# Output projection of batch 0 inside the last two groups of the softplus attention, with normalisations, weight splitting and the experts' combination moved beside it

## The chip, the core and the metric

The kernel runs on one core of a Trainium2 chip. Its time is the device time of one execution, in microseconds (us). Six processors matter. TensorE (PE in the profile) multiplies matrices; its weight loads are PEld. VectorE is DVE, ScalarE is ACT, GpSimd is POOL, and SyncE (SP) issues most transfers. Each works through its own queue in order, and they meet only at semaphores. The execution that was profiled took 1162.45 us, of which 1160.7 us is the span from the first to the last instruction; the median of three timed executions is 1160.43 us (1157.72 to 1162.77).

## The reference, cut to what matters

Two layers over 2 x 1024 tokens of width 256, in float32. Layer 0 has softplus attention and a mixture of eight experts, layer 1 softmax attention and a plain feed-forward part.

```python
h = tok(x, W0, W1)
h = h + attn0(layernorm(h), w_qkv, w_proj, b_proj)     # softplus attention
h = h + experts(layernorm(h), router_w, gate_up_w, down_w, ...)
h = h + attn1(layernorm(h), Wq, Wk, Wv, Wo)            # softmax attention
h = h + mlp(layernorm(h), w1, b1, w2, b2)
# attn0, 16 heads of 16 columns, one batch at a time:
scores = einsum('bhqd,bhkd->bhqk', q, k) * 16 ** -0.5
p = softplus(scores) ** 2 * causal
out = (p / (p.sum(-1) + 1e-9)) @ v
return einsum('btc,oc->bto', out, w_proj) + b_proj
# experts: two of eight experts per token
out = sum over the two of (a_e @ down_e.T + down_b_e) * weight_e
```

## The kernel before, in words

The residual stream `h` stays on chip as 16 tiles of 128 tokens by 256 columns; tiles 0 to 7 are batch 0 and 8 to 15 batch 1. The program is a row of stages, and each stage is one `nc.Block`: inside a block every engine has its own list of instructions, written by hand in the order in which it runs, and no engine enters the next block before all have left the one before.

`embed_phase` gathers token rows, multiplies them by `w1_tok`, and prepares the feed-forward weights (sign and transposition, `W_BLOCKS`). `qkv_phase` normalises `h` (`ln_vector`: moments, standard deviation by a ScalarE square root, rows `xn` by VectorE; then TensorE transposes them, ScalarE copies them out and VectorE makes the low parts), splits the weights into a high and a low part (L477, L441), and makes q, k and v. q and k are cut in three bf16 parts by ScalarE, VectorE and GpSimd (L464, L428, L448, L450), sent to DRAM and loaded back as `stacks`. For each of the eight units of q and k a batch has, `remainders` is VectorE's share.

`softplus_attention` works on eight groups of four heads, four groups for a batch. A group is 18 units (`units`) of up to 1024 score columns. A unit passes TensorE (`pe_scores`, L568 and L572), VectorE (cap, L741), ScalarE (Exp and Ln, L723 and L725), VectorE (maximum, L751) and GpSimd (square, L777), and then TensorE multiplies by the values (`pe_values`, L597), five units behind. Three pairs of PSUM banks turn, so TensorE may start the scores of unit s when the maximum of unit s-3 is done. Twice a group the sums leave through ScalarE (`oT`, L605), four transpositions into bank 7 (L612), ScalarE (`o_sb`, L732, which counts `o_taken`), and GpSimd with a VectorE reciprocal (L772, L755, L781) into `attn`. The tail of a group overlaps the head of the next.

`proj_phase` transposes `attn` in four chunks of four tiles (L817), copies them out (L838), multiplies by `wproj` (L826), and VectorE adds each tile to `h` (L848) and takes its statistics (L853). `experts_phase` normalises all 16 tiles, routes, runs 39 slots of tokens, and writes rows to DRAM. When all are written SyncE issues 16 transfers that bring them back, 8 for each batch, and a second block adds them: batch 0 by VectorE (L1294, statistics L1299), batch 1 by ScalarE (L1307) and GpSimd (L1315, L1319). Layer 1 repeats `qkv_phase`, has `softmax_attention`, `proj_phase` and then `mlp_phase`, which normalises batch 0, begins with its first hidden blocks, and normalises batch 1 beside them.

## Time and profile before

| | |
|---|---|
| timed, median of 3 | 1160.43 us |
| profiled execution | 1162.45 us, span 1160.7 us |
| mean granted TensorE clock | 0.859 |
| embedding, first qkv stage | to 59, to 118 us |
| softplus attention | 118 to 478 us |
| projection, experts, combination | to 498, to 664, to 691 us |
| second qkv stage | 691 to 751 us |
| softmax attention, projection, feed-forward | to 1057, to 1078, to 1160.7 us |

How to read it: over the span PE is busy 78%, DVE 70%, ACT 57%, POOL 44%. These are averages over stages with different limits; what an edit is worth shows only in the stage in which it stands and at the boundary behind it. In the page's line of slices the softplus attention shows VectorE at 9 tenths from slice 5 to 15, and TensorE at 6 or 7.

### The profile page before, as it was taken

To read this page: it belongs to the slowest core of one execution; us is meant where nothing else is said; L and a number is where in the kernel's file an instruction comes from. 1 tells how busy PE (TensorE), PEld (TensorE's weight loads), DVE (VectorE), ACT (ScalarE), POOL (GpSimd) and SP (SyncE) were. 2 spreads that over 40 slices of the span, in tenths; PEclk is the share of its full clock that TensorE was granted. 3 is DMA by queue.
4 is the path that set the end of the run, shared out by engine and by line. 5 is a ranking of instruction groups with operands and counts; after the bars stand their busy time and mean duration, and the time that the engine had idled before them with its cause. 6 is when DMAs were issued, how large, how long until landed. Compare 5 with 4: busy or idle time off the path is not lost. (4 is left out here: it accounts for less than half of the span.)

```text
span 1160.7 us, 17619 instructions
## 1 busy us (share of the span) xinstructions
PE 901.3 (78%) x5479; PEld 505.4 (44%) x5479; DVE 815.1 (70%) x1442; ACT 658.1 (57%) x869; POOL 509.8 (44%) x433
## 2 busy tenths in 40 slices
PE   5978667767677676764999807878999899988598
PEld 4856222222222222562666506624444344436487
DVE  0562899999999999466777666288777677723744
ACT  2544888988988988321333233305555455573664
POOL 5055788888888888203666455540000000000400
PEclk9979677787977777775999957859999999999899
DMA  5326830340440000083222242670343124000001
GB/s 202 117 74 198 110 55 1 55 55 0 54 54 0 0 1 1 1 297 138 82 88 87 65 145 97 188 98 2 56 56 56 22 37 56 2 2 1 1 23 51
DMA packets 46314, 76.19 MB, mean 66 GB/s; under 512 B 7648, under 2 KB 28384, under 8 KB 45856
## 3 DMA queue, kind: packets, MB, share of 16 engines
q1 hardware_dynamic: 41216, 60.80, 24.2%
q0 software_dynamic: 5024, 14.42, 4.0%
q8 instruction: 44, 0.72, 0.3%
q14 instruction: 30, 0.25, 0.1%
HBM read 53.11 MB, written 21.89 MB: 65 GB/s over the span
## 5 line engine op out<-in xcount | busy, mean ns | idle before, releaser
L568 PE MATMUL ps<-stacks 96*128 96x512 bf16 (+7 forms) x768 | 222.8, 368 | 111.1 <-DVE soft_probs L751 95.7
L777 POOL TENSOR_TENSOR soft_probs<-soft_probs 128x1024 f32<-128x1024 f32 x144 | 272.3, 1893 | 52.7 <-DVE soft_probs L751 52.4
L1476 DVE TENSOR_REDUCE mx<-ps 128x1 f32<-128x512 f32 (+3 forms) x384 | 183.9, 547 | 63.0 <-PE ps L1412 54.9
L1459 ACT ACTIVATE probs<-ps 128x1024 f32<-128x1024 f32 (+2 forms) x160 | 148.2, 938 | 124.4 <-PE ps L572 93.6
L741 DVE TENSOR_SCALAR soft<-ps 128x1024 f32<-128x1024 f32 x144 | 174.1, 1210 | 16.8 <-PE ps L572 13.9
L568 PEld LDWEIGHTS ps<-stacks 96*128 96x128 bf16 (+1 forms) x768 | 74.0, 105 | 250.0 <-DVE soft_probs L751 180.6
L751 DVE TENSOR_TENSOR soft_probs<-ps,soft 128x1024 f32<-128x1024 f32 x144 | 175.6, 1220 | 6.5 <-ACT soft L725 5.6
L723 ACT ACTIVATE soft<-soft 128x1024 f32<-128x1024 f32 x144 | 151.9, 1055 | 30.2 <-DVE soft L741 26.4
L725 ACT ACTIVATE soft<-soft 128x1024 f32<-128x1024 f32 x144 | 152.2, 1057 | 4.6
L1409 PE MATMUL ps<-stacks 96*128 96x512 bf16 (+3 forms) x384 | 116.6, 355 | 16.1 <-DVE mx L1476 10.4
L597 PE MATMUL ps<-soft_probs,vg 128*32 128x512 f32 (+3 forms) x768 | 109.4, 669 | 15.1 <-ACT oT L605 10.5
L572 PE MATMUL ps<-mask_kq,identb 128*128 128x128 bf16 x512 | 106.8, 239 | 0.0
L558 POOL COPY vg<-v_attn 128x512 f32<-128x512 f32 (+1 forms) x16 | 9.6, 611 | 200.7 <-PE ps L597 200.6
L1244 PE MATMUL ps<-ew,ffn_xT 128*128 x156 | 75.9, 610 | 0.6 <-issue 0.6
L1409 PEld LDWEIGHTS ps<-stacks 96*128 96x128 bf16 x384 | 37.1, 100 | 82.8 <-DVE mx L1476 64.0
L597 PE MATMUL ps<-probs,vg 128*32 128x512 f32 (+3 forms) x768 | 71.7, 492 | 0.0
L1585 POOL TENSOR_TENSOR h<-h,b_sb 128x256 f32 x16 | 14.1, 919 | 114.5 <-DVE mlp_xn L357 114.5
L887 PE MATMUL ps<-qkv_x,qkv_w 128*128 128x512 f32 x192 | 55.6, 443 | 10.8 <-DVE rest L428 7.5
L1174 ACT ACTIVATE ffn_xT<-ffn_xT 128x256 f32<-128x256 f32 x39 | 16.3, 418 | 81.2 <-DVE ffn_xT L1118 81.2
L1412 PE MATMUL ps<-mask_qk,identb 128*128 128x128 bf16 x256 | 56.9, 233 | 0.0
L1011 POOL DMA_INDIRECT y_rows<-ffn_xn,sidx x39 | 38.4, 986 | 41.6 <-DVE ffn_xn L1140 41.3
L572 PEld LDWEIGHTS ps<-mask_kq,identb 128*128 128x128 bf16 x512 | 55.2, 108 | 2.0
(203 smaller groups left out, 1406.1 us busy)
## 6 DMA issues: line engine op xcount, KB each, us to landing
stacks<-qk_parts SPq DMA_DIRECT2D x192, 128.0 KB, 5.9
qk_parts<-splits SPq DMA_DIRECT2D x32, 384.0 KB, 2.7
ew<-in_expert_w SPq DMA_DIRECT2D x8, 768.0 KB, 10.1
eb<-in_expert_b SPq DMA_DIRECT2D x1, 3072.0 KB, 20.3
raw_w<-in_w SPq DMA_DIRECT2D x2, 1024.0 KB, 9.8
x_rows<-ffn_xn SPq DMA_DIRECT2D x2, 1024.0 KB, 5.4
ffn_xT<-y_rows SPq DMA_DIRECT2D x8, 256.0 KB, 5.6
ew<-y_rows SPq DMA_DIRECT2D x8, 256.0 KB, 5.9
```

Source lines behind the costliest of these rows:

```text
L568: last = nc.tensor.matmul(ps[:, first_bank + bank, col:col + cols], stack[0:rows_, 1, j, i * P:(i + 1) * P], stack[0:rows_, 0, j, q0:q0 + ...
L572: last = nc.tensor.matmul(ps[:, first_bank + bank, col:col + P], identb[:], mask_kq[:], start=False, stop=True)
L597: last = nc.tensor.matmul(ps[32 * j:32 * j + 32, bank, 512 - cols:512], vg[:, i, j, :], prob(u)[:, half, col:col + cols], start=(i == 0), ...
L723: nc.scalar.activation(x, x, ACT.Exp).then_inc(e_done, 1)
L725: nc.scalar.activation(x, x, ACT.Ln, bias=1.0).then_inc(ln_done, 1)
L741: nc.vector.tensor_scalar(units.filled(soft[:, ring(i, s)], s), sc(i, s), CAP, None, ALU.min).then_inc(cap_done, 1)
L751: nc.vector.tensor_tensor(pr, sc(i, v), x, ALU.max).then_inc(mx_done, 1)
L777: nc.gpsimd.tensor_tensor(pr, pr, pr, ALU.mult).then_inc(sq_done, 1)
L1244: last = nc.tensor.matmul(ps[:, s % 2, :], sx[:, s % 2, k, :], ew[:, bass.ds(e, 1), k * 512:(k + 1) * 512], start=(k == 0), stop=(k == KC ...
L1409: scores = nc.tensor.matmul(ps[:, bank, 0:keys], stacks[0:KR, i, 0, j, t * P:(t + 1) * P], stacks[0:KR, i, 1, j, k0:k0 + keys], start=True ...
L1459: nc.scalar.activation(units.filled(probs[:, s % NP], s), units.filled(ps[:, 2 * (s % 2):2 * (s % 2) + 2, :], s), ACT.Exp).then_inc(p_done, 1)
L1476: nc.vector.reduce_max(dst, ps[:, MAX_BANKS[w % 3], 0:keys], AX.X).then_inc(am_done, 1)
```

## The change

The rows `xn`, until now a buffer of each stage, become one buffer `xn_all` that the attention stages use for other things meanwhile; so do the split weights (`wq_hl`). With that:

- **Early projection.** In groups 6 and 7 of the softplus attention, at the four places of `EARLY` (group, step), TensorE transposes two tiles of `attn` of batch 0 into bank 7, ScalarE copies them one step later, TensorE multiplies them by `wproj` two steps later into the same bank, and VectorE adds the result to two tiles of `h` three steps later. Eight statistics of batch 0 follow at the end of group 7. `proj_phase` of layer 0 does chunks 2 and 3 alone.
- **Normalisations.** Both batches' rows for the first qkv stage are made at the end of the embedding; batch 0's for the experts and for `mlp_phase` inside `proj_phase`; batch 0's for layer 1 at the end of the experts.
- **Combination.** One block instead of two. SyncE issues batch 0's 8 transfers, VectorE adds them at once. Batch 1's 8 transfers are issued at the start of the second qkv stage, into the third of the `stacks`, and VectorE adds them between its eight `remainders` of batch 0; TensorE and ScalarE alternate there between units of q, k and tiles of v.
- **Weights.** GpSimd alone splits them: layer 0's in the embedding, layer 1's beside `proj_phase` of layer 0.

```diff
@@ embed_phase
+                    pool.wait_ge(w_in["qkv0"], 1 + 16)
+                    weight_parts(pool, 0)
...
+                        if t % TB == TB - 1:
+                            ln_moments(dve, t // TB, t // TB)
+                    for b in range(B):
+                        ln_rows(dve, b, b)
...
+                    ln_deviation(act, 0, 0)
                     act.wait_ge(alpha_ps, 1 + 1)
                     nc.scalar.activation(alpha2[:], ps[:, 0, 0:D], ACT.Copy).then_inc(alpha_row, 1)
                     for n in range(len(W_BLOCKS) // 4):
+                        if n == 2:
+                            ln_deviation(act, 1, 1)
@@ helpers
+        def weight_parts(pool, layer):
+            nc.gpsimd.tensor_copy(wq_hl[0][:], wqkv_sb[layer][:]).then_inc(wq_hi, 1)
+            pool.wait_ge(wq_hi, 1 + layer + 1)
+            nc.gpsimd.tensor_tensor(wq_hl[1][:], wqkv_sb[layer][:], wq_hl[0][:].bitcast(F32),
+                                    ALU.subtract).then_inc(wq_lo, 1)
+        def add_rows(dve, t, rows_):
+            dve.wait_ge(back[t // 2], 32)
+            for k in range(2):
+                if k:
+                    dve.wait_ge(comb_done, 1 + 2 * t + 1)
+                nc.vector.scalar_tensor_tensor(h[:, t, :], rows_[:, t % TB, k, :], gap[:, 2 + k, t:t + 1], h[:, t, :],
+                                               ALU.mult, ALU.add).then_inc(comb_done, 1)
@@ qkv_phase, vector
-                    ln_vector(dve, n0, 0, xn)
                     ln_low_parts(dve, n0, x_hl, 0)
-                    ln_vector(dve, n0 + 1, 1, xn, known=(layer == 0))
-                    remainders(0)
+                    if layer == 0:
+                        remainders(0)
+                    else:
+                        for u in range(NF):
+                            remainders(0, [u])
+                            add_rows(dve, TB + u, rows_back)
+                            if u >= 1:
+                                row_moments(dve, TB + u - 1)
+                        row_moments(dve, NT - 1)
+                        ln_moments(dve, n0 + 1, 1)
+                        ln_rows(dve, n0 + 1, 1)
                     ln_low_parts(dve, n0 + 1, x_hl, 1)
@@ qkv_phase, sync
+                    if layer:
+                        load_rows_back(sp, 1, rows_back)
@@ softplus_attention
+        EARLY = ((NG - 2, 13), (NG - 1, 0), (NG - 1, 13), (NG - 1, 17))
...
+                        for r in early(it, s, 0):
+                            if r == 0:
+                                pe.wait_ge(w_in["rest"], 1 + 16 * 8)
+                                pe.wait_ge(attn_done, 1 + QC * NG // B)
+
+                            pe.wait_ge(o_taken, 1 + QC * it + (1 if s > 12 else -1))
+                            pe.wait_ge(ep_done, 1 + r)
...
+                        for r in early(it, s, 2):
+                            pe.wait_ge(ep_copy, 1 + r + 1)
...
+                        for r in early(it, s, 1):
+                            act.wait_ge(ep_T, 1 + r + 1)
+                            act.wait_ge(ep_ps, 1 + r)
+                            nc.scalar.activation(rowsT_e[:].rearrange("p k t r -> p (k t r)"), ps[:, 7, :],
+                                                 ACT.Copy).then_inc(ep_copy, 1)
...
+                        for r in early(it, s, 3):
+                            dve.wait_ge(ep_ps, 1 + r + 1)
+                            dve.wait_ge(res_bias, 1 + 2 * (r + 1))
+                            nc.vector.tensor_tensor(h[:, 2 * r:2 * r + 2, :], h[:, 2 * r:2 * r + 2, :],
+                                                    ps[:, 7, :].rearrange("p (t d) -> p t d", t=2),
+                                                    ALU.add).then_inc(ep_done, 1)
@@ proj_phase
+                        if n == (first if layer == 0 else NQ - 1):
+                            ln_deviation(act, 4 * layer + 2, 0)
...
+                    if layer == 0:
+                        ln_moments(dve, 2, 0)
+                    for t in range(4 * first, NT + 1):
...
+                        if t == TB + 1 and layer:
+                            ln_moments(dve, 4 * layer + 2, 0)
+                        if t == (TB + 4 if layer else TB):
+                            ln_rows(dve, 4 * layer + 2, 0)
```

TensorE, group 6, scores of units 14, 15 and 16 (`stacks`), values of unit 9 (`vg` 32x256). Before:

```order
L597 MATMUL ps<-soft_probs,vg 32x512 x3
L568 MATMUL ps<-stacks 128x512 [waits mx_done]
L568 MATMUL ps<-stacks 128x512
L597 MATMUL ps<-soft_probs,vg 32x256 [waits sq_done]
L597 MATMUL ps<-soft_probs,vg 32x256 x3
L568 MATMUL ps<-stacks 128x512 [waits mx_done]
L568 MATMUL ps<-stacks 128x512
L568 MATMUL ps<-stacks 128x512 [waits mx_done]
```

The same place after; `v_attn` is `attn`, `rowsT_e` holds its transposed tiles:

```order
L645 MATMUL ps<-soft_probs,vg 32x512 x3
L780 MATMUL ps<-ident,v_attn 128x128 [waits o_taken,ep_done,attn_done,w_in_rest]
L780 MATMUL ps<-ident,v_attn 128x128 x3
L616 MATMUL ps<-stacks 128x512 [waits mx_done]
L616 MATMUL ps<-stacks 128x512
L645 MATMUL ps<-soft_probs,vg 32x256 [waits sq_done]
L645 MATMUL ps<-soft_probs,vg 32x256 x3
L616 MATMUL ps<-stacks 128x512 [waits mx_done]
L616 MATMUL ps<-stacks 128x512
L787 MATMUL ps<-wproj_sb,rowsT_e 128x256 [waits ep_copy]
L787 MATMUL ps<-wproj_sb,rowsT_e 128x256 x3
L616 MATMUL ps<-stacks 128x512 [waits mx_done]
```

Ahead of unit 14's scores stands a wait for `o_taken` and four transpositions, ahead of unit 16's a wait for ScalarE's copy and four products.

TensorE where group 7 begins: its units 1, 2 and 3, and the values of group 6's unit 15, after the change:

```order
L616 MATMUL ps<-stacks 128x128
L620 MATMUL ps<-mask_kq,identb 128x128
L787 MATMUL ps<-wproj_sb,rowsT_e 128x256 [waits ep_copy]
L787 MATMUL ps<-wproj_sb,rowsT_e 128x256 x3
L645 MATMUL ps<-soft_probs,vg 32x512 [waits sq_done]
L645 MATMUL ps<-soft_probs,vg 32x512 x3
L616 MATMUL ps<-stacks 128x384 [waits mx_done]
```

Before, the values stood directly behind unit 2's scores; now both they and unit 3's scores stand behind the products.

VectorE in the second qkv stage, batch 0. Before (`L340` is batch 1's statistics, `L428` the eight remainders):

```order
L382 TENSOR_TENSOR qkv_x<-ps,qkv_x 128x512 [waits xT_done] x4
L340 BN_STATS stats<-h 128x6 x8
L345 BN_AGGR mv<-stats 128x2 [waits st_done,xn_done]
L345 BN_AGGR mv<-stats 128x2 [waits st_done] x7
L350 RECIPROCAL rsd<-sd 128x8 [waits sd_done]
L357 TENSOR_SCALAR xn<-h,mv,rsd 128x256 [waits xn_T,rsd_done]
L357 TENSOR_SCALAR xn<-h,mv,rsd 128x256 x7
L428 SCALAR_TENSOR_TENSOR rest<-ps,splits 128x512 [waits qk_lo,qk_hi] x8
```

After, one round of eight (here `stacks` is the buffer that batch 1's rows came back into):

```order
L463 SCALAR_TENSOR_TENSOR rest<-ps,splits 128x512 [waits qk_lo,qk_hi]
L430 SCALAR_TENSOR_TENSOR h<-stacks,gap,h 128x256 [waits back5]
L430 SCALAR_TENSOR_TENSOR h<-stacks,gap,h 128x256 [waits comb_done]
L435 BN_STATS stats<-h 128x6 [waits comb_done]
```

The remainders come one by one with two additions and a statistic between; the normalisation of batch 1 stands behind all eight.

## Rows read from the trace of the kernel before

**Rows 1.** One stretch: us; PE, PEld, DVE, ACT, POOL busy (count); granted clock; DMA
```profile
423.00:453.00 30.00, 20.79 (x137) 7.73 (x130) 28.32 (x26) 27.87 (x29) 25.46 (x17) 0.78 0.00 1
```

**Rows 2.** Timeline of group 6, units 14 to 16 (start, duration, instruction)
```profile
411.87 0.60 PE L568 MATMUL ps<-stacks 96*128 96x512 bf16 x2 [0.77 <-DVE soft_probs L751]
...
412.77 0.58 ACT L732 ACTIVATE o_sb<-ps 128x512 f32<-128x512 f32 x1
...
414.03 1.21 DVE L741 TENSOR_SCALAR soft<-ps 128x1024 f32<-128x1024 f32 x1
...
416.37 1.06 ACT L725 ACTIVATE soft<-soft 128x1024 f32<-128x1024 f32 x1
...
416.69 0.61 PE L568 MATMUL ps<-stacks 96*128 96x512 bf16 x1 [1.92 <-DVE soft_probs L751]
...
417.63 0.31 PE L572 MATMUL ps<-mask_kq,identb 128*128 128x128 bf16 x1
...
418.92 1.21 DVE L741 TENSOR_SCALAR soft<-ps 128x1024 f32<-128x1024 f32 x1
```

**Rows 3.** Timeline, head of group 7, and its unit 12
```profile
426.83 1.07 PE L597 MATMUL ps<-soft_probs,vg 128*32 128x512 f32 x8
...
428.13 1.06 ACT L725 ACTIVATE soft<-soft 128x1024 f32<-128x1024 f32 x1
...
430.37 1.22 DVE L741 TENSOR_SCALAR soft<-ps 128x1024 f32<-128x1024 f32 x1
...
453.17 1.23 DVE L741 TENSOR_SCALAR soft<-ps 128x1024 f32<-128x1024 f32 x1 [1.05 <-PE ps L572]
```

**Rows 4.** Timeline, end of group 7
```profile
471.85 1.94 PE L597 MATMUL ps<-soft_probs,vg 128*32 128x512 f32 x8 [2.56 <-POOL soft_probs L777]
```

**Rows 5.** Timeline of layer 0's projection and the experts' first scores
```profile
481.13 3.62 PE L826 MATMUL ps<-wproj_sb,attnT 128*128 128x256 f32 x16
482.27 0.42 DVE L848 TENSOR_TENSOR h<-h,ps 128x256 f32<-128x256 f32 x1 [5.43 <-PE ps L826]
...
497.24 0.75 DVE L853 BATCH_NORM_STATS2 stats<-h 128x6 f32<-128x256 f32 x2
...
506.76 9.31 PE L1197 MATMUL ps<-rw_sb,ffn_xT 128*128 128x8 f32 x64
```

**Rows 6.** Timeline of the first qkv stage's start, and its second transpositions
```profile
58.88 1.28 ACT L366 ACT_TABLE_LOAD   x1 [0.27 <-PEq L163]
...
60.75 5.82 DVE L357 TENSOR_SCALAR xn<-h,mv,rsd 128x256 f32<-128x256 f32 x8
61.94 3.51 POOL L441 TENSOR_TENSOR qkv_w<-wqkv_sb,qkv_w 128x1536 fp32r<-128x1536 f32 x1 [29.89 <-ACT qkv_w L477]
...
62.19 1.97 PE L391 MATMUL ps<-ident,xn 128*128 128x128 f32 x8 [4.58 <-DVE xn L357]
...
70.06 12.19 PE L887 MATMUL ps<-qkv_x,qkv_w 128*128 128x512 f32 x40 [1.46 <-issue]
...
84.24 1.91 PE L391 MATMUL ps<-ident,xn 128*128 128x128 f32 x16
```

**Rows 7.** Timeline of the combination and the second qkv stage
```profile
666.77 0.89 SPq L975 DMA_DIRECT2D ffn_xT<-y_rows  x2
...
676.38 2.80 DVE L1294 SCALAR_TENSOR_TENSOR h<-ffn_xT,gap,h 128x256 f32<-128x256 f32 x4 [12.45 <-PEq L1282]
...
702.31 4.75 PE L887 MATMUL ps<-qkv_x,qkv_w 128*128 128x512 f32 x12 [1.46 <-issue]
...
727.42 10.75 PE L887 MATMUL ps<-qkv_x,qkv_w 128*128 128x512 f32 x42
```

**Rows 8.** Source view of L1294: duration in ns, least, median, most
```profile
L1294 DVE SCALAR_TENSOR_TENSOR h<-ffn_xT,gap,h x16: 483/716/1021, 676.4 to 688.7; 128x256 f32<-128x256 f32 x16
```

**Rows 9.** Timeline of the feed-forward stage's start
```profile
1081.29 3.46 PE L391 MATMUL ps<-ident,mlp_xn 128*128 128x128 f32 x16 [4.71 <-DVE mlp_xn L357]
...
1088.30 0.78 ACT L1596 ACTIVATE hid<-ps,b_sb,alpha 128x512 f32<-128x512 f32 x1
```

More of the change, by code:

```diff
@@ L498, in qk, with v @@
                                      KC).then_inc(qk_ps, 1)
[L500 to L501 removed]
+                    def v(b, tiles=range(TB)):
+                        for t in tiles:
                             pe.wait_ge(v_done, 1 + max(TB * (m0 + b) + t - 1, 0))
```

327 lines of the change are left out of this document (161 added, 166 removed).

## The prediction

> **What bounds the kernel now.** I read the line of slices first, since the change touches five stages with different limits. VectorE stands at 9 tenths through the softplus attention, so there an instruction added to VectorE lengthens the time by itself. The view by window then puts a number on it: in 30 us of the last group VectorE is busy 28.32 us, ScalarE 27.87, GpSimd 25.46 and TensorE 20.79, at a granted clock of 0.78, so the stretch lies partly at 1.2 and partly at 2.4 GHz [rows 1]. TensorE has 9 us to spare in it, but only in pieces between waits, and its queue is in order. So I read the timeline at the four places where work is put in [rows 2 to 4], and then at the boundaries where work is taken out: the projection [rows 5], the start of either qkv stage [rows 6, 7] and the feed-forward stage [rows 9].
>
> All sums are against the profiled execution, 1162.45 us. The median of the runs is 1160.43, 2.0 lower, and the forecast is given on that scale.
>
> **A. Early projection, cost in the softplus stage.** One place holds four transpositions, a ScalarE copy, four products and a VectorE addition. The four products cost 1.81 us at 2.4 GHz, since eight of that form (16 entries) take 3.62 [rows 5], and twice that at 1.2 GHz. Four transpositions of 128 columns in float32 are 0.98 or 0.48 us: eight took 1.97 in one row and sixteen 1.91 in another [rows 6]. The ScalarE copy is 0.58 [rows 2], 0.65 with the signal. The addition of 512 columns from PSUM is not in the trace; one of 256 takes 0.42 [rows 5] and a capping of 1024 takes 1.21 [rows 2], so 0.42 to 1.21, and I take 0.69, a third of the way (the slope per column is about 1 ns).
>
> Place (6,13). TensorE began unit 14's scores at 411.87 [rows 2]. Now it first waits for the copy `o_sb`, which ends at 413.35, and transposes: the scores end at 413.35 + 0.48 to 0.98 + 0.60 = 414.4 to 414.9, where VectorE capped that unit at 414.03. That is some 0.9 late. Everything behind runs late by it, and there comes the second wait: ScalarE's copy stands behind unit 14's Ln, which ended at 417.43. TensorE multiplies from 418.1 for 1.8 to 3.6 us, and only then makes unit 16's scores, 1.25 us from 416.69 to 417.94 before, perhaps 0.85 at full clock. They end at 420.7 to 422.9; the cap was at 418.92 [rows 2]. So 1.7 to 3.9 us more. With the addition: 3.3 to 5.5, taken 4.2.
>
> Place (7,0). The transpositions cost 0.5 to 0.9. The products wait for the copy behind unit 1's Ln (end 429.19), and behind them stand the values of unit 15, 1.07 us (1.94 at the lower clock [rows 4]) and unit 3's scores, where the values had started at 426.83 and the cap at 430.37 [rows 3]: 429.8 + 1.8 to 3.6 + 1.1 to 1.9 + 0.85 = 433.6 to 436.4, which is 3.2 to 6.1 late. With the rest 4.5 to 7.5, taken 5.8, as cold TensorE is likely after such a wait.
>
> Place (7,13) is as the first; VectorE already idles 1.05 us close by [rows 3], so 3.5 to 5.6, taken 4.4. Place (7,17) is the group's tail: its products push the last values, which already waited 2.56 us for GpSimd [rows 4]: 0.9 to 2.7, taken 1.5. GpSimd's part and the statistics lie in the waits of the tail. Sum of the four +15.9 (12.2 to 21.3). The lower bound, if TensorE's slack hides all waits, is the four additions, +2.8.
>
> **Saved behind it.** The projection of layer 0 spans from its first product at 481.13 to its last statistic, which ends at 497.99 [rows 5]; 16 tiles in 16.9 us, 1.05 each, at VectorE's pace. Eight tiles less are 8.4, but batch 0's eight rows `xn` go in: of eight rows in 5.82 us one was stuck beside GpSimd's 3.51 [rows 6], which leaves 0.33 each for the other seven, 2.7 for eight. Half of that hides beside TensorE's chunks, and GpSimd's splitting of weights may block one row again (0.5): −8.4 + 1.4 + 0.5 = −6.5. The experts' scores started 8.8 us after that last statistic (506.76 − 497.99 [rows 5]); with batch 0's rows ready, its half of the statistics and rows, about 2.6, is gone from ahead of its transpositions. A in all: +15.9 − 6.5 − 2.6 = +6.8, with bounds −6.3 and +12.2.
>
> **B. Embedding and first qkv stage.** Moved ahead of the boundary are the ScalarE table load, 1.28 us [rows 6], the square root and the weight copies behind it: the block ends 3.0 later (1.3 to 4). Behind it the rows no longer stand on the path: eight took 5.82 us from 60.75, one of them stuck beside GpSimd's subtraction of 3.51, and the first product was at 70.06 [rows 6]. Transposing can start with the stage; taking out the statistics, the rows and their share of the wait leaves the first product at 67.6, so −2.5 (−4.3 to −1.5).
>
> **C. Combination and second qkv stage.** Batch 0's additions began at 676.38, 9.6 us after the first transfer was issued at 666.77; the instruction waited 12.45 us for the end of a block [rows 7]. Without the block and with 8 transfers in place of 16 they begin at about 672.9. A tile is two additions and a statistic: 2 × 0.52 + 0.38 = 1.42 us (0.52 is near the fastest, 483 ns [rows 8]; two statistics take 0.75 [rows 5]), 11.4 for eight, so that the last ends at 684.3; before it began at 688.7 [rows 8] and ended at 689.3. Beside GpSimd's additions the median was 716 and the worst 1021 ns [rows 8]. These GpSimd additions are gone. From the last addition's end to the first product it was 13.0 us (702.31 − 689.3 [rows 7]); of these 1.7 were the wait for batch 1's part, up to the stage's start at 691, and one more I count for work at the boundary that batch 1 no longer brings. So the first product comes at 684.3 + 10.3 = 694.6, 8 earlier. But the stretch from there to the second batch's first product, 25.1 us before (to 727.42 [rows 7]), is no longer TensorE's alone. Eight rounds of a remainder, two additions and a statistic are 0.65 (512 columns from PSUM, by half of a capping's 1.21 [rows 2] and some overhead) + 2 × 0.52 to 0.72 + 0.38 = 2.1 to 2.5, and they are paced by ScalarE, GpSimd and TensorE alternately; batch 1's aggregation, square root, rows and low parts stand behind the last. I put a round at 2.5 and the train behind it at 12: 694.6 + 20 + 12 = 726.6, and a cold TensorE at its start (the first 12 products took 4.75 [rows 7]) makes it 727. Value 0, −3 to +4. Here what was saved is spent again: VectorE's work for batch 1 moved behind batch 0's, not beside it.
>
> The Trainium skill (page "SBUF — State Buffer", section "Who interferes with whom") says that VectorE and GpSimd share a port pair under an exclusive lock, so that an instruction of VectorE with two SBUF inputs and one of GpSimd that reads SBUF exclude each other. This case's rows bear that out in part: a row of `xn` ran on beside the 3.51 us subtraction [rows 6], and the additions spread from 483 to 1021 ns [rows 8]. By that rule the additions of a round would be serial with GpSimd's two instructions of a unit, and a round would become longer than 2.5; it speaks against the change and is what the third rival prices from rows.
>
> **D. Before the feed-forward stage.** Batch 0's rows of `mlp_xn` are made inside the projection of layer 1, which ends 2.3 later for them; the sixteen transpositions, which waited 4.71 us for VectorE's rows at 1081.29 [rows 9], then run at once, and the first gelu at 1088.30 [rows 9] comes at 1085.2 to 1087.6: −1.9 (−3.1 to −0.7).
>
> **Sum.** +6.8 − 2.5 + 0 − 1.9 = +2.4: 1164.8 profiled, 1163 on the median's scale. With the ends of A from 3 to 10, the likeliest case alone is 1157 to 1168.
>
> **Rivals.**
> *The waits are hidden (0.27).* TensorE has slack of 9 us in 30 [rows 1], and scores are made some units ahead; a transposition may fall in a wait for VectorE that was there anyway (1.92 us before unit 16's scores [rows 2]), and then only the additions and about 2 us count: A = 5 − 9.1 = −4, and the sum −4 − 2.5 + 0 − 1.9 = −8.4, 1152. Against it: cap and scores follow each other within a unit, so no unit is in reserve at the two waits I read.
> *The clock stays low (0.20).* Waits in front of TensorE at the four places and in the second qkv stage leave it at 1.2 GHz; this is decided where the granted clock of the last group falls below 0.78. Then the products take 3.6 us and the values 1.94 [rows 4, 5], A ends at its bound +12, C at its bound +4, while B saves 1.5 and D 0.7: 12 + 4 − 1.5 − 0.7 = +13.8, 1174, slower.
> *GpSimd and VectorE exclude each other in the second qkv stage (0.15).* Two additions at the median 0.72 or the worst 1.02 [rows 8] in place of 0.52 add 0.4 to 1.0 us a round. Over eight rounds, where VectorE is the bound in about half, this is +3.5: 1166.5. For it speaks the spread of [rows 8]; against it, that ScalarE and TensorE take turns there and leave VectorE idle.
>
> **How the numbers follow.** The forecast has 0.38. What a measurement can tell from no change is 0.5%, 5.8 us: 1154.6 to 1166.2. Faster takes nearly the whole first rival and a little of the forecast's lower end: 0.27. Slower takes the second rival (0.20), half of the third and the forecast's upper end: 0.32. The rest, 0.41, is no change. The range for 8 in 10 goes from 1152 to 1173.
>
> **What would show it.** In the changed profile: VectorE idle, released by TensorE's scores, of 1 to 4 us at each of the four places, and the end of the softplus stage 12 to 20 us later than 478; the projection 13 to 14 us long; the second qkv stage's first product 8 us earlier relative to the experts' last write, but its second batch's first product not earlier; a low clock there. I am wrong if the softplus stage ends within 5 us of where it did (the first rival), or if the second batch's products start several us earlier than 61 us after the transfers were issued (727.42 − 666.77 = 60.7 [rows 7]).

## The result, and the profile after

The changed kernel took 1149.61 us (median, 1146.56 to 1156.31) against 1160.43 us: 0.991 of the time before, 95% interval 0.9889 to 0.9931. The forecast was 1163, no change, with 1152 as the lower end. It was wrong: the kernel is faster by 10.8 us, and the time lies below the range.

Both kernels were later run and profiled once more. I cut all four profiles at the same marks, each pair of marks being two rows of the timeline:

| stretch | before | after | change | forecast |
|---|---|---|---|---|
| A last scaling of the embedding (the matmul by `alpha_diag`) to first softplus scores | 64.4, 64.7 | 58.6, 60.9 | -4.8 | -2.5 |
| B softplus attention, to its last write of `attn` | 359.7, 360.1 | 374.3, 373.6 | +14.1 | +15.9 |
| C to the experts' first scores | 29.1, 29.2 | 18.4, 19.6 | -10.1 | -9.1 |
| D experts, to SyncE's first transfer back | 160.0, 160.0 | 160.4, 161.0 | +0.7 | 0 |
| E to the softmax attention's first scores | 85.1, 85.2 | 76.3, 77.4 | -8.4 | 0 |
| F softmax attention | 305.2, 305.0 | 303.4, 305.5 | -0.7 | 0 |
| G to the first gelu | 31.2, 31.2 | 28.8, 27.8 | -2.9 | -1.9 |
| H to the end | 72.4, 72.6 | 73.3, 73.4 | +0.9 | 0 |

The letters of the stretches are not the prediction's: its A is stretches B and C here, its B stretch A, its C stretch E, its D stretch G. The changes sum to -11.2. The two profiles of a kernel agree within 0.4 us for the kernel before, and within 2.3 for the kernel after, so a line of this table is known to 1 or 2 us. Most of the miss of 13.6 us (-11.2 against the forecast's +2.4) stands in stretch E; the rest in A and, smaller, in B, C and G.

The timeline of the kernel after at the first early place (group 6, units 14 to 16) answers to [rows 2]; its columns are start, duration, engine, line and instruction, and in brackets the idle time and its releaser:

```profile
408.83 0.58 ACT L810 ACTIVATE xn_all<-ps 128x512 f32<-128x512 f32 x1
...
409.66 0.63 PE L780 MATMUL ps<-ident,v_attn 128*128 128x128 f32 x4 [1.72 <-ACT xn_all L810]
...
414.07 0.58 ACT L814 ACTIVATE rowsT_e<-ps 128x512 f32<-128x512 f32 x1
...
414.70 3.78 PE L787 MATMUL ps<-wproj_sb,rowsT_e 128*128 128x256 f32 x8 [2.87 <-ACT rowsT_e L814]
...
418.28 0.63 PE L616 MATMUL ps<-stacks 96*128 96x512 bf16 x1
...
419.59 1.23 DVE L824 TENSOR_SCALAR xn_all<-ps 128x1024 f32<-128x1024 f32 x1 [4.11 <-PE ps L620]
...
421.86 0.68 DVE L842 TENSOR_TENSOR h<-h,ps 128x512 f32<-128x512 f32 x1
```

The reader sees the two waits of the forecast: 1.72 us for `o_sb`'s copy (L810), 2.87 for the copy of the transposed tiles (L814). After the second one TensorE runs the four products at its lower level of 1.2 GHz, 3.78 us, and VectorE idles 4.11 us for unit 16's scores. At the second place the same happens, with 4.79 us of idle VectorE; at the fourth, in the tail, the products are at 2.4 GHz, 1.99 us:

```profile
430.96 3.69 PE L787 MATMUL ps<-wproj_sb,rowsT_e 128*128 128x256 f32 x8 [2.70 <-ACT rowsT_e L814]
...
436.47 1.23 DVE L824 TENSOR_SCALAR xn_all<-ps 128x1024 f32<-128x1024 f32 x1 [4.79 <-PE ps L620]
...
479.91 1.99 PE L787 MATMUL ps<-wproj_sb,rowsT_e 128*128 128x256 f32 x8 [2.08 <-ACT rowsT_e L814]
...
489.92 8.44 PE L927 MATMUL ps<-wproj_sb,attnT 128*128 128x256 f32 x32
...
492.44 2.68 DVE L184 TENSOR_SCALAR xn_all<-h,mv,rsd 128x256 f32<-128x256 f32 x8
...
505.75 10.22 PE L1306 MATMUL ps<-rw_sb,ffn_xT 128*128 128x8 f32 x64
```

(VectorE's L824 is the capping, L741 before.) The last three rows answer to [rows 5]: half of the tiles, batch 0's rows in 2.68 us between them, and the experts' scores. From the combination to the second batch of the second qkv stage, answering to [rows 7]:

```profile
666.10 3.96 SPq L420 DMA_DIRECT2D ffn_xT<-y_rows  x8
669.74 1.92 DVE L430 SCALAR_TENSOR_TENSOR h<-ffn_xT,gap,h 128x256 f32<-128x256 f32 x4 [6.48 <-DMA ffn_xT<-y_rows]
...
690.03 2.90 PE L998 MATMUL ps<-qkv_x,wq_hl 128*128 128x512 f32 x6 [1.46 <-issue]
...
700.34 0.69 DVE L463 SCALAR_TENSOR_TENSOR rest<-ps,splits 128x512 f32<-128x512 f32 x1
700.95 1.23 DVE L430 SCALAR_TENSOR_TENSOR h<-stacks,gap,h 128x256 f32<-128x256 f32 x2
702.10 0.41 DVE L435 BATCH_NORM_STATS2 stats<-h 128x6 f32<-128x256 f32 x1
702.44 0.69 DVE L463 SCALAR_TENSOR_TENSOR rest<-ps,splits 128x512 f32<-128x512 f32 x1
...
718.90 10.88 PE L998 MATMUL ps<-qkv_x,wq_hl 128*128 128x512 f32 x42 [1.41 <-DVE qkv_x L205]
```

From SyncE's first transfer the additions begin 3.64 us later (before 9.61), the first product 23.9 (35.5), the second batch's first product 52.8 (60.7). A round, from one remainder to the next, is 702.44 - 700.34 = 2.10 us, and VectorE has no idle in it. The feed-forward stage, answering to [rows 9], begins earlier by 13.7 us:

```profile
1067.39 3.65 PE L214 MATMUL ps<-ident,xn_all 128*128 128x128 f32 x16 [3.64 <-PEq L896]
...
1074.56 0.78 ACT L1664 ACTIVATE hid<-ps,b_sb,alpha 128x512 f32<-128x512 f32 x1 [1.59 <-PE ps L1689]
```

### The profile page after: what moved, and what is told of

Same layout as the page of the kernel before. It is cut to its first block and busy times, and to the rows that moved or that the text cites. A ratio compares the mean times of both kernels' runs of the same rounds, so it can differ in the third digit from the quotient of the medians.

```text
span 1147.9 us, 17595 instructions
## 1 busy us (share of the span) xinstructions
PE 896.1 (78%) x5479; PEld 505.9 (44%) x5479; DVE 816.7 (71%) x1454; ACT 648.1 (56%) x851; POOL 502.2 (44%) x419
## 5 line engine op out<-in xcount | busy, mean ns | idle before, releaser
L824 DVE TENSOR_SCALAR xn_all<-ps 128x1024 f32<-128x1024 f32 x144 | 174.1, 1209 | 30.7 <-PE ps L620 26.6
L834 DVE TENSOR_TENSOR soft_probs<-ps,xn_all 128x1024 f32<-128x1024 f32 x144 | 175.6, 1219 | 6.3 <-ACT xn_all L803 5.3
L801 ACT ACTIVATE xn_all<-xn_all 128x1024 f32<-128x1024 f32 x144 | 151.9, 1055 | 44.8 <-DVE xn_all L824 41.4
L803 ACT ACTIVATE xn_all<-xn_all 128x1024 f32<-128x1024 f32 x144 | 152.2, 1057 | 4.6
L1478 PE MATMUL ps<-stacks 96*128 96x512 bf16 (+3 forms) x384 | 115.6, 352 | 16.9 <-DVE mx L1545 11.4
L645 PE MATMUL ps<-soft_probs,vg 128*32 128x512 f32 (+3 forms) x768 | 104.7, 642 | 10.1 <-ACT oT L653 10.1
L606 POOL COPY xn_all<-v_attn 128x512 f32<-128x512 f32 x8 | 4.8, 614 | 198.9 <-PE ps L645 198.9
L645 PE MATMUL ps<-probs,xn_all 128*32 128x512 f32 (+3 forms) x768 | 71.7, 492 | 0.0
L1653 POOL TENSOR_TENSOR h<-h,b_sb 128x256 f32 x16 | 13.4, 873 | 111.0 <-POOLq L896 108.4
L998 PE MATMUL ps<-qkv_x,wq_hl 128*128 128x512 f32 x192 | 51.2, 411 | 10.0 <-DVE rest L463 5.3
L488 POOL CAST splits<-rest 128x512 bf16<-128x512 f32 x32 | 21.0, 658 | 83.6 <-DVE rest L463 83.6
## 6 DMA issues: line engine op xcount, KB each, us to landing
ew<-in_expert_w SPq DMA_DIRECT2D x8, 768.0 KB, 10.8
eb<-in_expert_b SPq DMA_DIRECT2D x1, 3072.0 KB, 21.2
raw_w<-in_w SPq DMA_DIRECT2D x2, 1024.0 KB, 10.4
```

The source lines that it names most:

```text
L645: last = nc.tensor.matmul(ps[32 * j:32 * j + 32, bank, 512 - cols:512], vg[:, i, j, :], prob(u)[:, half, col:col + cols], start=(i == 0), ...
L801: nc.scalar.activation(x, x, ACT.Exp).then_inc(e_done, 1)
L803: nc.scalar.activation(x, x, ACT.Ln, bias=1.0).then_inc(ln_done, 1)
L824: nc.vector.tensor_scalar(units.filled(soft[:, ring(i, s)], s), sc(i, s), CAP, None, ALU.min).then_inc(cap_done, 1)
L834: nc.vector.tensor_tensor(pr, sc(i, v), x, ALU.max).then_inc(mx_done, 1)
L1478: scores = nc.tensor.matmul(ps[:, bank, 0:keys], stacks[0:KR, i, 0, j, t * P:(t + 1) * P], stacks[0:KR, i, 1, j, k0:k0 + keys], start=True ...
```

## The experiments

**What the early projection costs and returns.** no_early leaves it out; tail_only keeps two of its places, both in the tail of group 7.

```diff
-        EARLY = ((NG - 2, 13), (NG - 1, 0), (NG - 1, 13), (NG - 1, 17))
+        EARLY = ()                             # no_early; layer 0 projects 16 tiles
+        EARLY = ((NG - 1, 17), (NG - 1, 21))   # tail_only; layer 0 projects 12
```

> The kernel after, with no early projection: softplus attention without its transpositions, copies, products and additions, and the projection of layer 0 again over all 16 tiles, batch 0's statistics and rows inside it as in layer 1. All the rest of the change stays. My reading of the two traces: the four places cost 5.2, 5.7, 4.1 and -1.3 us, 13.6 in all, and gave back 7.7 in the projection. Undone: softplus attention 13.6 us shorter (about 360.5 from its first scores to its last write of the attention output), projection 8 to 9 longer, so 4.5 to 5.5 us faster than the kernel after, 1144 to 1145. Rival: the early projection pays for itself (the softplus stage was longer by the clock and not by the places), then 1149 to 1156.

> As no_early, but with two early places, both in the tail of group 7 (steps 17 and 21), which do tiles 0 to 3; the projection does 12 tiles. My reading: the place at step 17 cost nothing in the kernel after (cap of the last unit +11.04, last write of the attention output +9.73), since every engine waits there for GpSimd. So 0 to 1.5 us more in the softplus attention than no_early, and four tiles of 0.87 us less in the projection: 1141.5 to 1144. Rival: the tail is a chain in which the second place delays the last values and sums by 2 to 4 us, then 1144 to 1148.

Measured: no_early 1147.51 us (ratio to before 0.9866, 0.9834 to 0.9897), tail_only 1144.8 (0.9858, 0.9823 to 0.9894). The price of a place is read best from the start of VectorE's capping (L824) of every unit, counted from unit 12 of group 6 and less the same in the kernel before, in us (6.14 is unit 14 of group 6):

| capping of | 6.14 | 6.16 | 7.0 | 7.3 | 7.12 | 7.16 | 7.17 |
|---|---|---|---|---|---|---|---|
| no_early | 0.00 | 0.00 | 0.01 | 0.02 | -0.03 | -0.03 | -0.02 |
| tail_only | 0.00 | 0.00 | 0.00 | 0.01 | -0.24 | -0.23 | -0.23 |
| after | 0.67 | 4.62 | 5.19 | 10.06 | 10.87 | 14.40 | 14.95 |
| after, second profile | 0.67 | 3.69 | 4.26 | 9.62 | 9.95 | 13.76 | 14.32 |

Without places the units run as before to some hundredths, so the rest is the places: 5.2 and 4.3 us for the first, 5.7 for the second, 4.1 and 4.4 for the third. The tail has no capping any more, so there I take the time from the last capping to the last write of `attn`: 12.7 us in both profiles of the kernel before and in no_early, 11.4 in both of the kernel after, with one place, and 15.2 in tail_only and 16.8 in its second profile (tail_again), with two. So one place in the tail costs nothing, and two cost 2.5 to 4.1 us. The lengths of the whole attention, 361.7 us in tail_only and 361.5 in no_early, hide this: up to unit 12 of group 6, where the two kernels do the same, tail_only happened to be 1.8 us shorter, and my expectation that its two places cost nothing fell. The rows of tail_only's second place:

```profile
466.22 0.60 ACT L653 ACTIVATE oT<-ps 128x512 f32<-128x512 f32 x1 [4.69 <-PE ps L645]
...
467.36 1.99 PE L787 MATMUL ps<-wproj_sb,rowsT_e 128*128 128x256 f32 x8 [1.21 <-ACT rowsT_e L814]
...
469.39 0.69 DVE L842 TENSOR_TENSOR h<-h,ps 128x512 f32<-128x512 f32 x1 [5.09 <-PE ps L787]
...
470.13 0.66 PE L660 MATMUL ps<-ident,oT 128*128 128x128 f32 x4 [0.78 <-DVE h L842]
```

The four transpositions of the sums (L660) need the same bank 7 and wait until VectorE has added the place's result: they start 3.9 us after `oT`'s copy began, in the kernel before 0.65 (474.50 and 473.85).

Returned are, from the last write of `attn` to the last statistic, 22.8 us in no_early, 18.5 in tail_only and 12.7 in the kernel after (13.9 in its second profile): 10.1 for four places, more than the 8 to 9 expected. By these marks the early projection as built costs 3 to 4 us more than it returns, where I had expected 4.5 to 5.5. The timed runs don't tell no_early from the kernel after: their intervals overlap.

**How a place gets its price: the wait, or the piece.**

```diff
-        EARLY = ((NG - 2, 13), (NG - 1, 0), (NG - 1, 13), (NG - 1, 17))
+        EARLY = ((NG - 2, 13), (NG - 1, 1), (NG - 1, 13), (NG - 1, 18))
-                        for r in early(it, s, 2):          # four products
+                        for r in early(it, s, 3 + t):      # spread: two products each at 3 and 4
+                        for r in early(it, s, 3):          # whole_later: four at 3
-                        for r in early(it, s, 3):          # VectorE's addition
+                        for r in early(it, s, 5):          # spread (whole_later: 4)
```

> The kernel after, with the four products of a place split in two pairs, three and four steps after the transpositions and not all four two steps after, the addition five steps after; places 2 and 4 one step later. My reading: at place 1 TensorE stood 1.5 us in the wait for ScalarE's copy beyond the wait it had anyway, and then 3.6 us in cold products. The copy is now done before TensorE comes to it, and 1.8 us of products fit into what TensorE has to wait per unit (0.7 to 1.9). So a place costs about 2 us with its addition in place of 5: the softplus attention 8 us shorter than after, 1141 to 1144. Rival: the cold products themselves are the price, however they are cut, since TensorE is the bound while it is at 1.2 GHz: then 3 to 4 us a place, 1147 to 1149.

> As spread, but all four products of a place at once, three steps after the transpositions, and the addition four after. Separates two parts of the 5.2 us of place 1: the wait for ScalarE's copy that let TensorE stand and fall to 1.2 GHz, and the size of the piece. In spread place 1 cost 0.6 us of waiting and the addition, with products at 2.4 GHz (1.13 and 1.08 for two). My reading: the wait was the cause: four products at 2.4 GHz are 1.9 to 2.2 us, of which the unit's slack hides 1.5, so under 1 us more a place than spread, softplus attention 370 to 372. Rival: the piece is what counts: 2 to 3 us more a place, 373 to 376.

> whole_later again, timed. In one look its softplus attention was 364.8 us long (kernel after 374.3 and 373.6, no place at all 361.5) and its projection 12.7, as in the kernel after: the products no longer stand in a wait for ScalarE's copy and ran at 2.4 GHz in three of four places. Expected from the marks: 9 us faster than the kernel after less the drift, 1140 to 1144, ratio to before 0.981 to 0.985. Rival: the look was lucky in the clock and the price of a place lies in the piece of 2 to 3.8 us, then 1144 to 1149 as spread.

Both edits also move the second and the fourth place by one step. Measured: spread 1145.73 us (0.9862, 0.983 to 0.9894), softplus attention 369.9 us; whole_later 1139.79 in one run, 364.8 us; timed again, 1138.7 (0.9793, 0.977 to 0.9816), 363.2 us; a third profile with the same stage (both, below) has 366.6. The four products at the first place in spread (two and two) and in the second profile of whole_later:

```profile
414.40 1.13 PE L787 MATMUL ps<-wproj_sb,rowsT_e 128*128 128x256 f32 x4
...
415.92 1.08 PE L787 MATMUL ps<-wproj_sb,rowsT_e 128*128 128x256 f32 x4
```

```profile
414.57 1.99 PE L787 MATMUL ps<-wproj_sb,rowsT_e 128*128 128x256 f32 x8
```

No idle time stands in front of them, and they run at 2.4 GHz: 1.99 us where the kernel after has 2.87 of waiting and 3.78 of work. One step more of distance behind ScalarE's copy takes the three places together from 15.0 us (14.3 in the second profile) to 2.8 (whole_again) or 5.2 (whole_later and both). Place by place, in the order whole_later, both, whole_again:

| place | after, two profiles | three profiles with the products one step later |
|---|---|---|
| first | 5.2, 4.3 | 4.1, 4.1, 1.2 |
| second (also moved) | 5.7, 5.7 | -0.2, -0.2, 0.4 |
| third | 4.1, 4.4 | 1.3, 1.3, 1.3 |

At the second and third place the price was the wait with the lower clock behind it, and not the size of the piece, which is unchanged; at the second place the move by one step may have its share, which no run separates. At the first place it is the clock: in whole_later and both the wait is gone, but the transpositions (1.09 us) and products (3.12) ran partly at 1.2 GHz all the same, and the place costs nearly what it did. Only in whole_again, with both at 2.4 GHz (0.63 and 1.99), did it fall to 1.2. Cutting the piece in two gained nothing: spread's three places cost 6.5 us and its tail is 15.2 us long in place of 12.7, and its time is above the 1141 to 1144 expected.

**Where stretch E's 8.4 us come from: the combination, its loop, and what paces it.** comb_two_blocks puts the combination and the order of the second qkv stage back (16 transfers ahead of a second block, batch 1 by ScalarE and GpSimd); comb_one_block does the same without the second block. more_stats and adds_behind change the loop:

```diff
                         for u in range(NF):
                             remainders(0, [u])
                             add_rows(dve, TB + u, rows_back)     # adds_behind: behind all eight remainders
                             if u >= 1:
+                                dve.wait_ge(comb_done, 1 + 2 * (TB + u))      # more_stats: three lines
+                                for x in range(2):
+                                    nc.vector.bn_stats(twice[:, 2 * u + x, :], h[:, TB + u - 1, :])
                                 row_moments(dve, TB + u - 1)
```

> The kernel after, with the combination as in the kernel before: a second block, 16 transfers issued ahead of it, batch 0 added by VectorE, batch 1 by ScalarE and GpSimd beside it; batch 1 normalised in the second qkv stage ahead of batch 0's remainders, whose units of q, k and tiles of v are in the old order. Batch 0's normalisation and layer 1's weight splitting stay early. My reading: the combination and the loop of eight rounds are most of what the forecast missed. From SyncE's first transfer: additions begin at +9.6 (after: +3.6), take 13.1 beside GpSimd (10.4), second qkv stage's first product +33 (23.9), softmax attention's first scores at +82.5 (76.3): 6 us slower than the kernel after, 1155 to 1156.5. Rival: the gain came from the early normalisation and the weights, which stay: then the softmax attention begins at +77 and the time is 1149.5 to 1151.

> As comb_two_blocks, but all in the experts' block: no boundary between SyncE's transfers and the additions. My reading: the additions waited for the block, whose end waited for SyncE's 16 issues (8.1 us); without it they begin at +3.6 as in the kernel after, beside transfers and GpSimd. ScalarE makes batch 0's square root behind its 16 scalings, so the first product of the second qkv stage is at about +30 and the softmax attention at +79.5, half of the way. Rival: with 16 transfers in the queues the first pair lands later, additions begin at +5.5 to +6, the figure that the forecast used.

> The kernel after, with two more statistics of VectorE in seven of the eight rounds of the second qkv stage (written to an unused buffer). Says who paces the rounds of 2.10 us. My reading: VectorE does, since its rows follow each other without a gap (0.61 + 1.15 + 0.34) and TensorE's 12 products take 1.92 at full clock: rounds become 2.78, the second batch's first product comes 4.8 us later, the time 4 to 5 us longer. Rival: TensorE paces them and VectorE has room: rounds stay within 2.3, the product comes under 1.5 us later.

> The kernel after, with batch 1's additions and statistics behind all eight remainders and not between them. My reading: the interleaving hides what it can, since VectorE is full in the rounds; behind the remainders the additions are a train of their own (8 times 1.5 us) less what VectorE idled in the rounds: remainders alone run at TensorE's 1.9 to 2.1 us, so the second batch's first product is 8 to 11 us later and the time 1158 to 1160. Rival: VectorE's additions slow the rounds as much as they would cost behind them, then the product moves under 3 us.

Measured from SyncE's first transfer, in us (times: comb_two_blocks 1159.05, ratio 0.9983, 0.9964 to 1.0001; the others one run each, 1160.32, 1159.44, 1162.75):

| | additions | first product | second batch | softmax attention |
|---|---|---|---|---|
| before (two profiles) | 9.6, 10.1 | 35.5, 36.0 | 60.7, 61.0 | 85.1, 85.2 |
| comb_two_blocks | 10.1 | 33.2 | 58.3 | 81.5 |
| comb_one_block | 3.6 | 34.6 | 60.3 | 84.7 |
| after (two profiles) | 3.6, 3.5 | 23.9, 23.4 | 52.8, 51.9 | 76.3, 77.4 |
| more_stats | 3.6 | 24.5 | 57.4 | 81.6 |
| adds_behind | 3.7 | 23.4 | 61.8 | 86.7 |

Putting the combination back costs 4.7 of the 8.4 us (81.5 against 76.8, the mean of after); the other 3.6 are left for what stayed, the early normalisation and weight splitting, which no run took out by itself. Ten profiles with this combination lie between 73.8 and 77.4 us, so the 4.7 may be 4 to 8. (By its median comb_two_blocks is 9.4 us above the kernel after. Its softplus attention was 376.1 us long, 2 more, which the edit doesn't touch: seven profiles with this stage lie between 373.6 and 376.7. I can't place all of the 9.4.) The block's end held the additions back by 6 us, but taking it away alone gained nothing, where I had expected half of the way: in comb_one_block batch 0's square root stands behind ScalarE's 16 scalings of batch 1 and a table load of 1.28 us, VectorE waits for it, and its eight rows take 5.14 us beside GpSimd's additions, 2.67 in the kernel after:

```profile
682.96 0.62 DVE L175 BATCH_NORM_AGGREGATE mv<-stats 128x2 f32<-128x6 f32 x8
686.79 0.20 DVE L180 RECIPROCAL rsd<-sd 128x8 f32<-128x8 f32 x1 [3.21 <-ACT sd L189]
687.03 5.14 DVE L184 TENSOR_SCALAR xn_all<-h,mv,rsd 128x256 f32<-128x256 f32 x8
```

The first product then came at 702.97, though these rows end at 692.17; the trace names only the boundary for most of that, and it stays open. So taking away the boundary pays only with batch 1 out of the way; whether moving batch 1 pays with the boundary left in, no run shows.

The loop. VectorE in more_stats, and in adds_behind:

```profile
705.60 1.22 DVE L430 SCALAR_TENSOR_TENSOR h<-stacks,gap,h 128x256 f32<-128x256 f32 x2
706.75 0.74 DVE L477 BATCH_NORM_STATS2 twice<-h 128x6 f32<-128x256 f32 x2
707.41 0.40 DVE L435 BATCH_NORM_STATS2 stats<-h 128x6 f32<-128x256 f32 x1
707.73 0.67 DVE L464 SCALAR_TENSOR_TENSOR rest<-ps,splits 128x512 f32<-128x512 f32 x1
...
710.46 0.67 DVE L464 SCALAR_TENSOR_TENSOR rest<-ps,splits 128x512 f32<-128x512 f32 x1
```

```profile
703.07 0.69 DVE L463 SCALAR_TENSOR_TENSOR rest<-ps,splits 128x512 f32<-128x512 f32 x1 [1.41 <-ACT splits L504]
705.17 0.69 DVE L463 SCALAR_TENSOR_TENSOR rest<-ps,splits 128x512 f32<-128x512 f32 x1 [1.41 <-ACT splits L504]
...
715.37 0.98 DVE L430 SCALAR_TENSOR_TENSOR h<-stacks,gap,h 128x256 f32<-128x256 f32 x2
```

With two statistics more a round is 2.73 us, so VectorE paces it. With nothing but the remainder in it a round is still 2.10, and VectorE idles 1.41: there TensorE's twelve products pace it. My expectation of 1.92 for TensorE was wrong; in the kernel after both engines are full (GpSimd too: 0.80 and 1.23 of the 2.10), and 1.41 us of VectorE's work per round was hidden at no cost. adds_behind pays for it in full: its second batch is 9 to 10 us later, and it is no faster than the kernel before.

**The first qkv stage.** rows1_late, and both (the same edit on whole_later), move one call:

```diff
-                    for b in range(B):
-                        ln_rows(dve, b, b)          # end of the embedding
+                    ln_rows(dve, 0, 0)
...
+                        ln_rows(dve, 1, 1)          # first qkv stage, ahead of the remainders
                         remainders(0)
```

> The kernel after, with batch 1's eight rows made in the first qkv stage, behind batch 0's low parts and ahead of its remainders, where they stood before. My reading: the softplus attention began 4.9 us earlier than in the kernel before and not only the 2.2 of the first product, because batch 0's first remainder no longer stands behind batch 1's normalisation (first remainder 2.30 us after the first product now, 3.64 before) and the 48 products of batch 0 took 12.45 in place of 14.35. Undone: the transpositions begin 1.4 us earlier (at 61.6), the 48 products take 14.3 again, the softplus attention begins at 113.3 to 113.9. Rival: the 48 products stay at 12.4 (it was TensorE's clock at the stage's start), then it begins at 111.7.

> whole_later with batch 1's rows back in the first qkv stage, as in rows1_late. There the transpositions began 1.4 us earlier after the embedding's last scaling and the 48 products of batch 0 were not slower. If batch 1's early rows cost 1.4 us: first product at +11.0 after that scaling (12.5 to 13.7 in kernels with early rows), softplus attention at +57.6 to +59 (median 59.5 there), 1 to 2 us faster than whole_again. Rival, my first reading: they save 2 us, then softplus attention at +61 and 1 to 2 us slower than whole_again.

Measured: rows1_late 1150.6 us (one run), both 1139.64 (0.9807, 0.9775 to 0.9839). Stretch A is 57.6 us long in either run, the shortest of all; twelve profiles of kernels with early rows have 58.0 to 62.2. The transpositions began 7.13 us after the last scaling (8.57 with early rows), and the 48 products of batch 0 took 12.8 us, in rows1_late:

```profile
60.10 1.94 PE L214 MATMUL ps<-ident,xn_all 128*128 128x128 f32 x16 [1.54 <-PEq L230]
63.98 2.96 PE L998 MATMUL ps<-qkv_x,wq_hl 128*128 128x512 f32 x12 [1.95 <-issue]
67.36 9.40 PE L998 MATMUL ps<-qkv_x,wq_hl 128*128 128x512 f32 x36 [0.41 <-DVE rest L462]
```

So my reading after the result, that batch 1's early rows shorten this stretch, fell: they cost 1.4 us at the embedding's end, since TensorE's next work waits for them there, and would cost 0.41 us later. Timed, the run both is not to be told from whole_again, where 1 to 2 us were expected. Of the 4.8 us of stretch A, 3.1 and 4.1 are the first product (16.55 us after the scaling before, 13.4 and 12.5 after). The other 1.2 us go with TensorE's clock behind it: the 48 products took 14.3 and 14.6 us before, at a granted clock of 0.84 and 0.82, and 12.5 and 13.5 after, at 1.00 and 0.87; of the difference nearly all lies in the first twelve, 5.1 and 5.4 us against 3.0 and 4.3. Over all kernels with the early rows they took 12.4 or 13.5 to 14.2, so the gain comes and goes from run to run, and what decides it is open.

**How far two runs of one kernel lie apart.**

> The kernel before itself: how far two profiles and two medians of one kernel lie apart, on the marks that I read (first product of the first qkv stage 70.06, softplus attention 359.7 long, SyncE's first transfer 666.77, from there 9.6, 35.5, 60.7 and 85.1 us to the additions, the second qkv stage, its second batch and the softmax attention). Expected: ratio 1 within its interval; the start of the first qkv stage within 2 us (it follows the gathers), the softplus attention within 2, the stretch from the transfers to the softmax attention within 2.5. Rival: the profile of before was a slow one by 4 us or more in one of these stretches, and part of what I give to the change is that.

> The kernel after itself, for the same reason and beside tail_again. Kernels with its softplus stage took 374.0 to 376.8 us in it, and with its second qkv stage 73.9 to 76.3 from the transfers to the softmax attention. Expected: softplus attention 376, that stretch 75.7, the time 1149 to 1152, ratio 0.989 to 0.993. Rival: the drift between calls is larger than that (the time outside 1146 to 1155).

> tail_only again, beside after_again on the same chip. The tail's two places cost nothing (softplus attention 361.7 us against 361.5 with no place at all) and save four tiles of the projection, so 3 to 7 us faster than after_again: 1143 to 1147. Rival: the difference of tail_only to the kernel after was drift, then within 2 us of after_again.

Measured: before_again 1161.76 us, ratio 0.9999 (0.9981 to 1.0016), marks within 0.5 us; after_again 1149.71, 0.9892 (0.9854 to 0.9929); tail_again 1144.92, 0.9845 (0.9804 to 0.9885), though its softplus attention was 364.5 us long this time (first products of the tail at 3.18 us where tail_only had 1.99), and 4.8 us faster than after_again, with intervals that overlap. whole_again at 1138.7 beats both kernels: 2.1% faster than the kernel before, with an interval that doesn't meet the one of the kernel after.

## Why the prediction was wrong, step by step

**The step that failed is C: "Value 0, -3 to +4".** Its two movements were right in kind: the first product came 11.6 and 12.6 us earlier, and part of it is spent in the loop and behind it. But it held that all of it is spent, "moved behind batch 0's, not beside it", and that is where it fails: in the rounds TensorE needs 2.10 us anyway, and batch 1's additions and statistics stand beside it. Behind the rounds (adds_behind) they cost the 9 to 10 us back. The terms were sized wrong, nearly all to one side, and their sum (second batch's first product 60 us after the first transfer) is the time of the kernel before, where 52.8 and 51.9 were measured:

- The additions "begin at about 672.9", 6.1 us after the transfer's issue. Measured 3.64: the DMA landed its first pair that soon. I had the landing from a median over transfers that share the queues; the first one is done sooner. It is not for want of other transfers: in comb_one_block, with 16 issued, the additions also began at 3.60. 2.5 us.
- A tile of additions and statistic at 1.42 us, 11.4 for eight. Measured 10.4 and 10.0 to the last addition's end: 1 us. (Two additions alone take 0.99. The kernel before's last addition ended at 689.55, not 689.3, so the 13.0 to its first product were 12.8.) From there to the first product 9.9 in place of 10.3.
- "I put a round at 2.5 and the train behind it at 12." The round was 2.10, the lower end of my own 2.1 to 2.5, and from the first remainder to the last statistic it is 17.7 us. But 3.6 us pass from the first product to the first remainder, which the sum leaves out, so 21.2 stand against my 20; the train is what missed, 7.7 us from the last statistic's end (711.24) to the second batch's first product in place of 12. One after another the steps are 0.62 (aggregation), 0.60 (to the rows, with the root), 2.67 (rows), 3.68 (sixteen transpositions) and some 3.4 (four copies and low parts at 0.86), 11.0 in all and near my 12; but the transpositions began at 713.82, while the rows ran until 715.05, and the copies and low parts run beside both. Round, start and train together: 3.5 to 4 us.
- The cold TensorE at the stage's start did come (six products in 2.90 us, then 1.53 each six), but stands inside the 3.6 us.

**A, the early projection: right in mechanism and size but for the tail.** Places at 4.2, 5.8, 4.4 and 1.5 us against 5.2 (4.3), 5.7, 4.1 (4.4) and -1.3 (-1.3). (The second one's upper end was added wrongly: 436.2 and not 436.4, 5.8 us late and not 6.1; the term taken doesn't hang on it.) The waits stood where the forecast put them, for `o_taken` and for ScalarE's copy, and "a cold TensorE is likely after such a wait" is what the rows show. The tail's term was missed: I charged the products against the last values, but these waited 2.56 us for GpSimd in [rows 4], which is longer than the products' 1.99. Over the seven profiles with this stage the tail is 1.3 us shorter than before in three and 0.1 longer in four. The projection and the experts' head gave 10.1 in place of 9.1.

**B, the embedding and the first qkv stage: half.** The first product's -2.5 was -3.1 and -4.1; the stretch behind it, which I had at 0, gave 1.2 more, with the first twelve products at a higher clock, as told above.

**D, the feed-forward stage: right**, -1.9 against -2.9 to the first gelu and +0.9 behind it.

**The rivals.** The first ("the waits are hidden", 1152) came out nearest in time and is false: the waits are there in full. The second (the clock stays low, 1174) is half true: products at 3.3 to 3.8 us at three places, but from group 7's first capping to its last the granted clock was 0.77 and 0.80, against 0.80 in either profile before, and in the second qkv stage of the kernel after only the first dozen products were slow.

The third (GpSimd and VectorE exclude each other in the loop) has its mechanism right and its price wrong. In every round VectorE's first addition takes 0.48 us, as alone, and the second, begun while GpSimd's cast runs, 0.71. The clearest case is in adds_behind, where one addition began 0.12 us behind GpSimd's subtraction:

```profile
713.10 1.21 POOL L490 TENSOR_TENSOR splits<-rest,splits 128x512 bf16<-128x512 f32 x1
...
713.22 1.37 DVE L430 SCALAR_TENSOR_TENSOR h<-stacks,gap,h 128x256 f32<-128x256 f32 x1
```

It ended at 714.59, 0.28 us after GpSimd's 714.31. So do the others: in six profiles no addition that began beside a GpSimd instruction ended less than 0.27 us after it. GpSimd waits likewise; in a round its two instructions go from 0.61 and 1.17 us to:

```profile
699.00 0.80 POOL L488 CAST splits<-rest 128x512 bf16<-128x512 f32 x1
699.88 1.23 POOL L490 TENSOR_TENSOR splits<-rest,splits 128x512 bf16<-128x512 f32 x1
701.10 0.80 POOL L488 CAST splits<-rest 128x512 bf16<-128x512 f32 x1
```

The Trainium skill (page "SBUF — State Buffer", section "Who interferes with whom") calls the shared port pair an exclusive lock, and these rows agree. What I drew from it, a round longer than 2.5 us, did not come: the round is 2.10, less than the 0.99 and 1.78 that the four instructions take alone, since only the last 0.28 us of an addition have to stand behind GpSimd, and the rest overlaps. The lock costs VectorE 0.24 us a round, where the rival had 0.4 to 1.0, and by adds_behind TensorE needs the 2.10 anyway.

**The range.** Its lower end came from adding the first rival alone. The terms of C were nearly all taken on the long side and none of them had a rival of its own, so that they would all be short together was outside it.

## What to carry to other kernels

When work is put into an in-order queue, count first how long the engine will stand for the work's own input: here one step more behind ScalarE's copy was worth about 10 us over three places, while the same work directly behind the copy cost more than it saved. Work in a tail that waits for another engine is free only as far as the wait reaches and the buffer it borrows is not needed: one place cost nothing, two cost 2.5 to 4.1 us. Work between full rounds is free as far as another engine paces them. The room can be read before: the idle time in brackets at that place. And a row of small steps behind each other must be summed by what starts on the first piece, not by whole steps.

## What the runs showed of the hardware

- In the two profiles of the kernel after, waits of 2.70 to 2.94 us in front of TensorE were followed by four products of 3.32 to 3.78 us (1.2 GHz for most or all of them), waits of 2.08 by 1.99 us (2.4 GHz). The wait alone doesn't decide it: in tail_only 1.99 us followed a wait of 3.24, in tail_again 3.18 a wait of 2.04, and in whole_again the products of the fourth place took 3.61 with no idle time in front.
- Two additions of VectorE over 256 columns, SBUF to SBUF: 0.99 us alone, 1.23 beside GpSimd's cast and subtraction to bf16, 1.47 beside its float32 additions of 256 columns. An addition that begins while a GpSimd instruction on SBUF runs ends 0.27 us or more after it, however long that takes (1.37 us in adds_behind).
- The addition of 512 columns from PSUM to SBUF, which the trace of before didn't have, is 0.68 us.
